# A token stage in steps of one batch, and normalisations scaled on ScalarE

**Trace summary.** The page is one execution under the profiler, slowest core; times in us unless marked ns, Lnnn a source line. Parts: engine busy times, 40 slices in busy tenths (PEclk is TensorE's granted clock), DMA queues, the critical chain, the costliest instruction groups (busy, mean ns, idle before and its releaser), DMA issues. The chain is left out here.

```text
span 4297.8 us, 56963 instructions
## 1 busy us (share of the span) xinstructions
PE 3045.0 (71%) x13196; PEld 2093.2 (49%) x13196; DVE 3008.8 (70%) x6431; ACT 2161.1 (50%) x4259; POOL 2929.9 (68%) x3305
## 2 busy tenths in 40 slices
PE   2279888988888888432804999989998998212880
PEld 1134444444444444222701787777777787202770
DVE  4459988888888888782621788778778787712662
ACT  1145555555555555212501778778777787102550
POOL 2149988988898899645515878878878875365450
PEclk6579999999999999656955999999999999556995
DMA  9233444443343444433631000000000000422663
GB/s 152 78 94 100 116 103 103 107 104 92 97 115 98 106 105 103 130 124 113 218 103 40 1 12 5 8 13 5 8 11 7 9 8 1 140 71 87 222 213 89
DMA packets 277568, 355.80 MB, mean 83 GB/s; under 512 B 28051, under 2 KB 248084, under 8 KB 267300
## 3 DMA queue, kind: packets, MB, share of 16 engines
q1 hardware_dynamic: 218596, 278.18, 24.3%
q10 hardware_dynamic: 41216, 52.89, 3.7%
q0 software_dynamic: 17472, 21.66, 1.7%
HBM read 269.71 MB, written 82.86 MB: 82 GB/s over the span
## 5 line engine op out<-in xcount | busy, mean ns | idle before, releaser
L808 POOL TENSOR_TENSOR mb_dbu<-mb_du,mb_bb 128x375 f32<-128x375 f32 x1024 | 943.6, 942 | 133.0 <-DVE mb_du L847 68.3
L759 ACT ACTIVATE mb_da<-mb_dt,mb_a_neg 128x375 f32<-128x375 f32 x1024 | 559.3, 569 | 340.8 <-DVE mb_hs L894 296.7
L2097 POOL TENSOR_TENSOR at_pr<-at_pr,at_gs 125x750 f32<-125x750 f32 x384 | 551.9, 1437 | 30.1
L649 PE MATMUL mb_py<-mb_hcd,mb_ident 128*128 128x375 f32 x1152 | 525.2, 543 | 34.6 <-DVE mb_hcd L886 34.5
L894 DVE TENSOR_TENSOR_SCAN mb_hs<-mb_da,mb_hs,mb_dbu 128x375 f32<-128x375 f32 x512 | 488.3, 985 | 11.7 <-ACT mb_da L759 6.2
L894 DVE TENSOR_TENSOR_SCAN mb_hs<-mb_da,mb_dbu 128x375 f32<-128x375 f32 x512 | 455.4, 924 | 58.1 <-ACT mb_da L759 26.9
L794 POOL TENSOR_TENSOR mb_hcp<-mb_hs,mb_cc 128x375 f32<-128x375 f32 x448 | 425.3, 949 | 72.4 <-DVE mb_hs L894 67.3
L2016 DVE TENSOR_REDUCE at_mx<-at_sc 125x1 f32<-125x750 f32 x384 | 357.9, 932 | 154.2 <-PE at_sc L1802 153.5
L2008 DVE TENSOR_TENSOR at_plo<-at_pt,at_phi 125x375 fp32r<-125x375 f32 x768 | 384.1, 541 | 70.7 <-ACT at_phi L1903 64.6
L886 DVE TENSOR_TENSOR mb_hcd<-mb_hs,mb_cb 128x375 f32<-128x375 f32 x576 | 302.3, 527 | 116.4 <-PE mb_cb L632 116.1
L1814 PE MATMUL at_pt<-at_ident,at_pr 125*125 125x125 f32 x2304 | 354.4, 289 | 28.7 <-DVE at_plo L2008 14.4
(11 more groups left out here) (240 smaller groups left out, 6391.9 us busy)
## 6 DMA issues: line engine op xcount, KB each, us to landing
mb_bb<-brow SPq DMA_DIRECT2D x128, 750.0 KB, 5.6
f_wb<-wsc SPq DMA_DIRECT2D x62, 1028.0 KB, 5.3
mb_cc<-brow SPq DMA_DIRECT2D x224, 187.5 KB, 3.2
wsc<-f_ws ACTq DMA_DIRECT2D x16, 1024.0 KB, 5.6
f_xg<-xs SPq DMA_DIRECT2D x62, 193.5 KB, 5.5
f_wf<-in_f_W ACTq DMA_DIRECT2D x32, 256.0 KB, 5.7
xs<-tok_empty SPq DMA_DIRECT2D x1, 7546.5 KB, 77.9
mb_xs<-xln SPq DMA_DIRECT2D x16, 375.0 KB, 5.6
```

The lines of the kernel that those rows point to most:

```text
L649: nc.tensor.matmul(py[:, c, 0:H], ident[:], (hcp if by_pool(n) else hcd)[:, x % 4], start=False, stop=(at_j % (UNITS // 2) >= UNITS // 2 - ...
L759: nc.scalar.activation(da[:, j % DA, 0:H], dt[:, d, c, k * H:(k + 1) * H], ACT.Exp, scale=a_neg[:, d, c, n:n + 1]).then_inc(da_ready, 1)
L808: nc.gpsimd.tensor_tensor(dbu[:, j % 4], du[:, d, c, k * H:(k + 1) * H], bb[:, g % 4, n % BN], ALU.mult).then_inc(dbu_ready, 1)
L2097: nc.gpsimd.tensor_tensor(pr[:, u % 3], pr[:, u % 3], gs[:, c:c + 1].to_broadcast([T, L]), ALU.mult).then_inc(scaled, 1)
```

**Timings so far.**

| what | before |
|---|---|
| time, median of 3 runs (lowest to highest) | 4305.88 us (4293.69 to 4310.95) |
| the profiled execution: time, span | 4299.53 us, 4297.8 us |
| PE, DVE, ACT, POOL busy, share of the span | 71%, 70%, 50%, 68% |
| token stage, 0 to 205 us: PE, DVE, ACT, POOL busy | 59.56, 99.67, 35.56, 35.24 us |
| first expert stage, prologue, 1790 to 1925 us: PE, DVE, ACT, POOL busy | 46.33, 120.59, 26.45, 71.42 us |
| second expert stage, prologue, 3670 to 3820 us: PE, DVE, ACT, POOL busy | 36.48, 102.38, 16.32, 64.98 us |

**Reference program.**

```python
# token stage: x (8, 64, 750) -> h (8, 750, 128)
y = einsum('bcl,dc->bdl', x, W_proj) + b_proj
y = depthwise_conv3(y, W_dw) + b_dw
y = silu(einsum('bdl,ed->bel', y, W_pw) + b_pw)
h = layer_norm(transpose(y, (0, 2, 1)), gamma, beta)
# then four residual branches, each of a normalised h
h = h + mamba_block(layer_norm(h))      # both directions; its result is normalised again, with gamma and beta, then silu + x
h = h + moe_top1(layer_norm(h))         # 8 experts
h = h + attention(layer_norm(h))
h = h + moe_top2(layer_norm(h))         # normalises its input once more, with gamma and beta
```

**Modification.** The token stage becomes a pipeline over single batches: in iteration `it` each engine does one step of several batches (projection of batch `it`, SiLU of `it - 1`, ..., reversal of `it - 6`). Its loops are unrolled. The stores move from ScalarE to SyncE, in the queue that fills the tables, behind those fills. The fills start after GpSimd has waited for the weights. Multiplication by gamma, addition of beta and the residual sum move from VectorE to GpSimd; the reversed copy moves from ScalarE to VectorE. Both scalings of a batch become six ScalarE activations each, with `rstd` as scale and `-mean * rstd` as bias; GpSimd computes that bias in two more small instructions. The expert stages' prologues get the same scalings on ScalarE, and more iterations between the steps of a batch (`S1`, `S2`, `TURN`, `CHOOSE`). The Mamba stage, the normalisation stage and attention are not touched.

The core of the diff:

```diff
+def scaled_by_act(nc, out, x, rstd, shift):
+
+    for k in range(NT):
+        ins = nc.scalar.activation(out[:, k], x[:, k], ACT.Identity, scale=rstd[:, k:k + 1], bias=shift[:, k:k + 1])
...
+def scale_and_shift(nc, rstd, shift, var_eps, mv, consts, step):
+
+    step(nc.gpsimd.tensor_tensor(rstd, var_eps, consts[:, 0], ALU.pow))
+    step(nc.gpsimd.tensor_tensor(shift, rstd, consts[:, 1], ALU.mult))
+    return nc.gpsimd.tensor_tensor(shift, shift, mv[:, :, 0], ALU.mult)
...
         def _(sp):
+            for b in range(2):
+                sp.dma_start(x[:, b], a["x"][b]).then_inc(x_loaded[b], 16)
...
             sp.wait_ge(empty_made, 2)
             for s in slots:
                 n = s.shape[0] // 128
                 sp.dma_start(s.rearrange("(s p) c -> p s c", p=128), empty[:, 0:n]).then_inc(filled, 16)
+            for b in range(B):
+                sp.wait_ge(res_ready, b + 1)
+                sp.dma_start(res0_s[b].rearrange("(k p) c -> p k c", p=T), res[:, b % 2]).then_inc(res_stored[b % 2], 16)
+                sp.wait_ge(fwd_ready, b + 1)
+                sp.dma_start(xln_s[2 * b], fwd[:, b % 2]).then_inc(fwd_stored[b % 2], 16)
+                sp.wait_ge(bwd_ready, b + 1)
+                sp.dma_start(xln_s[2 * b + 1], bwd[:, b % 2]).then_inc(bwd_stored[b % 2], 16)
             sp.wait_ge(filled, 16 * len(slots))
...
+            def read_turned(b):
+                act_e.wait_ge(turned, b + 1)
+                if b >= 2:
+                    act_e.wait_ge(var1_ready, b - 1)
+                    act_e.wait_ge(scaled, b - 1)
+                nc.scalar.activation(xt[:, b % 2].rearrange("p (a k) c -> p a (k c)", a=2), tiles3(pt), ACT.Copy).then_inc(xt_ready, 1)
+
+            def first_apply(b):
+                act_e.wait_ge(rstd1_ready, b + 1)
+                if b >= 3:
+                    act_e.wait_ge(res_ready, b - 2)
+                scaled_by_act(nc, h0[:, b % 3], xt[:, b % 2], rstd[:, b % 2, 0], shift[:, b % 2, 0]).then_inc(scaled, 1)
+
+            def second_apply(b):
+                act_e.wait_ge(rstd2_ready, b + 1)
+                if b >= 2:
+                    act_e.wait_ge(turned_back, b - 1)
+                    act_e.wait_ge(res_ready, b - 1)
+                scaled_by_act(nc, xn[:, b % 2], h0[:, b % 3], rstd[:, b % 2, 1], shift[:, b % 2, 1]).then_inc(xn_ready, 1)
+
+            def read_back(b):
+                act_e.wait_ge(turned_back, b + 1)
+                if b >= 2:
+                    act_e.wait_ge(fwd_stored[b % 2], 16 * (b // 2))
+                    act_e.wait_ge(bwd_ready, b - 1)
+                nc.scalar.activation(split(fwd[:, b % 2]), halves(pk), ACT.Copy).then_inc(fwd_ready, 1)
+
+            for it in range(LAST):
+                for b, step_of in ((it, read_proj), (it - 1, silu), (it - 2, read_turned), (it - 5, read_back),
+                                   (it - 3, first_apply), (it - 4, second_apply)):
+                    if 0 <= b < B:
+                        step_of(b)
 
...
+            def second_stats(b):
+                dve.wait_ge(h0_ready, b + 1)
+                if b >= 2:
+                    dve.wait_ge(xn_ready, b - 1)
+                ln_stats(nc, h0[:, b % 3], stats[:, b % 2, 1], mv[:, b % 2, 1], var_eps[:, b % 2, 1], step, spare[:]).then_inc(var2_ready, 1)
+
+            def reverse(b):
+                dve.wait_ge(fwd_ready, b + 1)
+                if b >= 2:
+                    dve.wait_ge(bwd_stored[b % 2], 16 * (b // 2))
+                nc.vector.tensor_copy(bwd[:, b % 2], backward(fwd[:, b % 2])).then_inc(bwd_ready, 1)
+
+            for it in range(LAST):
+                for b, step_of in ((it - 3, first_stats), (it - 4, second_stats), (it, convolve), (it - 6, reverse)):
+                    if 0 <= b < B:
+                        step_of(b)
 
...
+            def roots(var_ready, rstd_ready, b, r):
+                pool.wait_ge(var_ready, b + 1)
+                scale_and_shift(nc, rstd[:, b % 2, r], shift[:, b % 2, r], var_eps[:, b % 2, r], mv[:, b % 2, r], consts,
+                                step).then_inc(rstd_ready, 1)
+
+            def residual(b):
+                pool.wait_ge(xn_ready, b + 1)
+                if b >= 2:
+                    pool.wait_ge(res_stored[b % 2], 16 * (b // 2))
+                nc.gpsimd.tensor_tensor(res[:, b % 2], h0[:, b % 3], xn[:, b % 2], ALU.add).then_inc(res_ready, 1)
+
+            def gamma_beta(b):
+                pool.wait_ge(scaled, b + 1)
+                at = h0[:, b % 3]
+                nc.gpsimd.tensor_tensor(at, at, gamma[:].unsqueeze(1).to_broadcast(wide), ALU.mult).then_inc(gb_step, 1)
+                pool.wait_ge(gb_step, b + 1)
+                nc.gpsimd.tensor_tensor(at, at, beta[:].unsqueeze(1).to_broadcast(wide), ALU.add).then_inc(h0_ready, 1)
+
+            fill()
+            for it in range(LAST):
+                if 0 <= it - 3 < B:
+                    roots(var1_ready, rstd1_ready, it - 3, 0)
+                if 0 <= it - 4 < B:
+                    roots(var2_ready, rstd2_ready, it - 4, 1)
+                if 0 <= it - 5 < B:
+                    residual(it - 5)
+                if 0 <= it - 3 < B:
+                    gamma_beta(it - 3)
 
 
...
+    S1, S2, TURN, CHOOSE = (1, 3, 4, 6) if O else (0, 1, 2, 4)
+    LAST = B + CHOOSE
...
+            def first_apply(b):
+                act.wait_ge(rstd1_ready, b + 1)
+                if b >= 3:
+                    act.wait_ge(res_ready, b - 2)
+                    if not O:
+                        act.wait_ge(var2_ready, b - 2)
+                x = turned[:, b % 2] if O else res[:, b % HS]
+                scaled_by_act(nc, gl[:, b % 3], x, rstd[:, b % 2, 0], shift[:, b % 2, 0]).then_inc(g_scaled, 1)
+
+            def second_apply(b):
+                act.wait_ge(rstd2_ready, b + 1)
+                x = res[:, b % HS] if O else gl[:, b % 3]
+                scaled_by_act(nc, xn[:, b, :, 0:D], x, rstd[:, b % 2, 1], shift[:, b % 2, 1]).then_inc(xn_ready, 1)
+
+            for it in range(LAST):
+                if O and 0 <= it - 2 < B:
+                    silu(it - 2)
                 if O and it < B:
                     read_sums(it)
+                if 0 <= it - TURN < B:
+                    read_back(it - TURN)
+                if 0 <= it - S1 < B:
+                    first_apply(it - S1)
+                if 0 <= it - S2 < B:
+                    if res_s is not None:
+                        act.wait_ge(res_ready, it - S2 + 1)
+                        act.dma_start(tiles(res_s[it - S2]), res[:, (it - S2) % HS]).then_inc(h_stored[(it - S2) % HS], 16)
+                    second_apply(it - S2)
                 if 1 <= it <= E:
                     store_w(it - 1)
                 if it < E:
                     split_hi(it)
...
-            for it in range(B + O + 1):
-                if 0 <= it - O < B:
-                    root(var1_ready, rstd1_ready, it - O, 0)
-                if 0 <= it - O - 1 < B:
-                    root(var2_ready, rstd2_ready, it - O - 1, 1)
-                if O and 0 <= it - 1 < B:
-                    gamma_beta(it - 1)
+            for it in range(LAST):
+                if 0 <= it - S1 < B:
+                    roots(var1_ready, rstd1_ready, it - S1, 0)
+                if 0 <= it - S2 < B:
+                    roots(var2_ready, rstd2_ready, it - S2, 1)
+                if O and 0 <= it - S1 < B:
...
-            def first_apply(b):
-                dve.wait_ge(rstd1_ready, b + 1)
-                x = turned[:, b % 2] if O else res[:, b % HS]
-                ln_apply(nc, gl[:, b % 3], x, mv[:, b % 2, 0], rstd[:, b % 2, 0]).then_inc(g_scaled, 1)
-                if not O:
-                    dve.wait_ge(g_scaled, b + 1)
-                    nc.vector.tensor_tensor(res[:, b], res[:, b], gl[:, b % 3], ALU.add).then_inc(res_ready, 1)
...
             def second_stats(b):
                 if O:
                     dve.wait_ge(silu_ready, b + 1)
                     dve.wait_ge(h_loaded[b % HS], 16 * (b // HS) + 16)
-                    nc.vector.tensor_tensor(res[:, b % HS], res[:, b % HS], gl[:, b % 3], ALU.add).then_inc(res_ready, 1)
+                else:
+                    dve.wait_ge(g_scaled, b + 1)
+                if b >= 2:
+                    dve.wait_ge(xn_ready, b - 1)
+                nc.vector.tensor_tensor(res[:, b % HS], res[:, b % HS], gl[:, b % 3], ALU.add).then_inc(res_ready, 1)
+                if O:
                     dve.wait_ge(res_ready, b + 1)
                 x = res[:, b % HS] if O else gl[:, b % 3]
                 ln_stats(nc, x, stats[:, b % 2, 1], mv[:, b % 2, 1], var_eps[:, b % 2, 1], step, spare[:]).then_inc(var2_ready, 1)
-
```

More of the change, by code:

```diff
@@ L153, in stage_tok @@
         ypad = m.sb("ypad", [D, 2, L + 2])
[L154 to L159, removed]
-        fwd, bwd = m.sb("fwd", [D, 2, L]), m.sb("bwd", [D, 2, L])
[L161 to L165, removed]
+        conv, act = m.sb("conv", [D, 2, L]), m.sb("act", [D, 2, L])
```

(118 more changed lines are left out.)

73 lines of the change are left out of this document (43 added, 30 removed).

**Estimate beforehand.** The prediction took three successive stretches to lie on the path, with GpSimd pacing the pipelined token stage. Savings of 42 + 18 + 2 = 62 us gave about 4244 us, range 4205 to 4282.

**Effect.** The edit saved 1.7% of the run time.

The changed kernel took 4233.74 us (median of 4 runs, 4230.86 to 4234.31) against 4303.58 us of the kernel before (4 runs on the same chip, 4293.69 to 4310.95): the medians lie 69.8 us apart (1.6%). The ratio estimated from the runs is 0.9829, with a 95% interval of 0.9808 to 0.9849, that is 1.7% less. The profiled execution after took 4230.86 us over a span of 4229.1 us, 68.7 us less than the span of 4297.8 before.

The account below looks back on a forecast made before the run.

Parts of the forecast that it names:

- The sum of 62 us: Whole kernel: savings of 42 us in the token stage, 18 in the first expert stage and 2 in the second.
- Token stage: 42 us predicted: Token stage: as a pipeline paced by its busiest engine, it ends near 163 us instead of 205.
- The end of the hold: Token stage: with two buffers, batch 2 waits for batch 0's store, queued behind the fills, until roughly 95 us.
- The pace: Token stage: GpSimd sets the time per batch, some 10 us of work, 12 with waits for VectorE.
- First expert prologue: 18 us predicted: First expert stage: scalings on ScalarE no longer stretch; six iterations save about 18 us after a longer drain.
- a batch at 12 to 13 us: First expert stage: root, two scalings, weight split, subtraction and next root still take 12 to 13 us, against 15.69 a batch.
- Second expert prologue: 2 us predicted: Second expert stage: little shortening per batch and a longer drain leave 2 us saved.
- of nearly the same length: Second expert stage: the batch of about 11.7 us meets a new loop about as long.
- no gamma pass collides there: Second expert stage: no multiplication by gamma collides, given with the small saving of 2 us.
- What a stretch saves the whole keeps: Whole kernel: the three changed stretches follow one another, closed by barriers or routing, so their savings add, 62 us in all.

**Why the prediction came close, and where its steps failed.**

The prediction said 4244 us; the kernel took 4233.74 us, inside the range of 4205 to 4282 and faster as forecast. The sum of 62 us came near the measured 69.8 us partly by luck, because errors cancelled: the second expert prologue saved 7.5 us more than forecast and stretches that nobody touched were 10.8 us shorter, while the untouched Mamba stage took 11.6 us more.

**The main cause.** Of the 68.7 us of the span, 43.6 came from the token stage (208.8 to 165.2 us): it runs as a pipeline in which a batch costs 9.65 us where a lockstep pair cost 21.4 us a batch, and GpSimd, busy for 8.98 of the 9.65 us, sets the pace. With the new token stage alone the kernel took 4249.58 us against 4290.89, and its token stage lasted 158.4 us. Three rivals for this part were tried one at a time. With the scalings back on VectorE, the stage still took 161.2 us; with the stores back on ScalarE, 161.3 us; the old order with its loop written out, 205.7 us. What was not taken apart is the new order from the three passes (gamma, beta, residual) that went to GpSimd with it, and from the reversed copy that went to VectorE. That the order is the larger part is an argument, from the profile before: there VectorE was busy for 99.67 / 8 = 12.5 us of each batch's 21.4, so it did not set the pace.

**The second cause.** The two expert prologues saved 16.4 and 9.5 us, by the scalings on ScalarE: with these alone put back on VectorE the prologues lasted 158.5 and 127.1 us, about as long as before (159.2 and 124.8). VectorE had set the pace: before the change it was busy for 15.40 of a batch's 15.69 us in the first prologue and for 11.38 of 11.67 us in the second, after it for 9.26 of 15.30 and 5.49 of 9.96 us. In the first prologue six of its scalings took 6.79 us over GpSimd's operations, against 1.63 us when GpSimd left them alone; on ScalarE six took 2.40 us.

**Token stage: 42 us predicted, 43.6 measured.** The step that the zeroing of the scratch tables (the fills), now issued later, would hold batch 2 until batch 0's store had landed, and that the rest would run at GpSimd's pace, held. Its two numbers did not, and they cancel. The end of the hold was put at about 95 us and came at 104.7 us. The prediction's own terms gave more than 95: in the kernel before the large fill was issued at 15.06 us, and 10 us later plus 77.9 us to land is about 103 us. The pace was put at 12 us a batch, with 2 us of waits for VectorE that hardly came: it was 9.65 us, close to the 10 us that had been summed for GpSimd alone. The fill's landing sets the hold: over five kernels with this pipeline the large fill landed 70.6 to 77.7 us after its issue, and the stage's length less that number was 86.8 to 90.5 us.

**First expert prologue: 18 us predicted, 16.4 measured.** The size was right, the reason for what remained was not. The prediction put a batch at 12 to 13 us, by the chain through the scalings and the weight split, with VectorE still colliding with GpSimd. The batches took 10.5 to 15.3 us, and the longest shows ScalarE held by a DMA issue: 5.30 us to issue a weight's store, the weight split late by it, and GpSimd 4.11 us idle for that split. This is read from the trace and was not tried. The long issues do not come from the scalings: with these back on VectorE and the wider distances kept they took up to 5.70 us, and in the kernel before 0.35 to 0.37 us.

**Second expert prologue: 2 us predicted, 9.5 measured.** This is the term of the sum that was off by most. The prediction set a batch of 11.7 us against a new loop "of nearly the same length". The new loop took 9.96 us: a root (GpSimd's inverse square root) with its small multiplications of about 1.9 us, the twelve scalings of about 4.6 us, the weight split of about 1.1 us and GpSimd's subtraction of about 2.3 us. The reason given, that no gamma pass collides there, was right about the scalings, each six of which took 1.62 us in the kernel before. But the 11.7 us were VectorE's own work: it was busy for 11.38 us of the batch, with 3.24 us of scalings and a residual sum that took 2.98 us where it takes 0.96 us after the change. With the scalings gone and the sum no longer stretched VectorE was busy for 5.49 us and did not set the pace any more.

**"What a stretch saves the whole keeps" failed.** The Mamba stage, not touched and behind a barrier, took 11.6 us more (1559.6 to 1571.2). A second execution of the kernel before took 1560.0 us, and every kernel with a written-out token loop 1563.3 to 1571.2 us, the one with the new token stage alone 1568.7. Part of this is scatter: three traces with the same token stage and the same Mamba code took 1564.1, 1568.7 and 1571.2 us, 7.1 us apart. That all six traces with a written-out loop lie above both of the kernel before speaks for a cost of some us that came with the token stage's code, but does not show one. The old kernel with nothing but its loop written out was slower by 0.25% (0.09 to 0.41%), and 3 to 4 us of that stood in Mamba, which is within the scatter. More instruction packets move in Mamba (55 before, 122 after), without the lengths following their number. The cause is open.

**What to carry to other kernels.**

Where the busiest engine works for little more than half of a batch's time, order the steps so that different batches are at different steps, and sum the engine that will then set the pace; put the long passes that collide with GpSimd on ScalarE, but look at what ScalarE has to issue, since an issue can hold it longer than the work moved there. In a pipeline with two buffers, look for the first store that queues behind a bulk transfer: it sets when the pipeline's full pace begins. Here another issuer shortened that wait, but its own issues then cost as much. Where an engine is busy for nearly all of a batch, what is taken off it counts, whether or not it collides with anything. Measure the stages that a change leaves alone too, and trace the same code more than twice before a few microseconds are read as an effect.

**What the runs showed of the hardware that was not expected.**

- One DMA issue took 32.45 us on SyncE, in the queue of a fill of 7546.5 KB that was still on its way, where later stores of the same kind took 0.28 to 1.13 us to issue, and where ScalarE issued the same store in 0.53 us during the fill; and the fill itself landed after anything from 70.6 to 77.9 us in eight executions.
- A small operation stretched tenfold, where six scalings stretched fourfold (1.63 to 6.75 us). VectorE's addition of epsilon on 125x6 values took 0.17 us alone and 1.77 us as it began beside GpSimd's 1.81 us residual; in the timeline of the token stage after:

```profile
116.61 1.81 POOL L374 TENSOR_TENSOR tok_res<-tok_h,tok_xn 125x768 f32<-125x768 f32 x1
116.68 1.77 DVE L129 TENSOR_SCALAR tok_var_eps<-tok_mv 125x6 f32<-125x6 f32 x1
```

- A stage without a changed line took other times behind other code: Mamba 1559.6 and 1560.0 us behind the token stage's loop, 1563.3 to 1571.2 us in six traces behind written-out ones. Up to 7.1 us of that is scatter between traces of the same code.
